# Spreading the slots' inverse roots over the partitions: four products with a broadcast root column as weights, in place of one product with diagonal blocks

## The diff under test

VectorE no longer waits for the root and no longer builds the diagonal blocks; after posting the mean squares it goes on in its list. GpSimd signals the root of these spreads on a semaphore of its own, root, on which TensorE waits. TensorE spreads the roots itself: four products, one for each 128 slots, whose stationary operand is the root column, read with stride zero as a 128 x 128 matrix, and whose moving operand is the identity. Each writes 128 columns of the same bank as before. The result in the bank is the same matrix.

```diff
-            def power(h):
+            def power(h, name="rstd_ready"):
                 ln[0] += 1
                 pool.wait_ge(sem("var_ready"), ln[0])
-                pool.tensor_tensor(rstd[h][:], ve[h][:], minus_half[:], ALU.pow).then_inc(sem("rstd_ready"), 1)
+                pool.tensor_tensor(rstd[h][:], ve[h][:], minus_half[:], ALU.pow).then_inc(sem(name), 1)
...
-                if stage in ("slots", "ctx", "ve"):
+                if stage in ("slots", "ctx"):
                     power(h)
+                elif stage == "ve":
+                    power(h, "root")
...
                     dve.wait_ge(sem("ss_ps"), q + 1)
                     dve.tensor_scalar(ve[h][:], bank(h, 0)[:, 0:TT], 1.0 / D, 1e-6, ALU.mult, ALU.add).then_inc(sem("var_ready"), 1)
-                    ln[0] += 1
-                    dve.wait_ge(sem("rstd_ready"), ln[0])
-                    for j in range(TT):
-                        ins = dve.tensor_scalar(S1[h][:].rearrange("p j d -> p (j d)")[:, j * P:(j + 1) * P], ident[:], rstd[h][:, j:j + 1], None, ALU.mult)
-                    ins.then_inc(sem("diag"), 1)
...
-                    pe.wait_ge(sem("diag"), q + 1)
-                    pe.matmul(bank(h, 1), ones[:], S1[h][:].rearrange("p j d -> p (j d)")[:, 0:T], start=True, stop=True).then_inc(sem("rsb_ps"), 1)
+                    pe.wait_ge(sem("root"), q + 1)
+                    for j in range(TT):
+                        ins = pe.matmul(bank(h, 1)[:, j * P:(j + 1) * P], rstd[h][:, j:j + 1].to_broadcast([P, P]), ident[:], start=True, stop=True)
+                    ins.then_inc(sem("rsb_ps"), 1)
```

## What the kernel has to compute

```python
for _ in range(3):                                    # NUM_ITERS
    sn = slots * rsqrt(mean(slots * slots, axis=-1) + 1e-6) * slot_norm_w
    q = sn @ Wq.T
    scores = einsum('bkd,bmd->bkm', q, k_proj) / 16
    attn = softmax(scores, axis=-2)                   # over the slots
    attn = attn / (sum(attn, axis=-1) + 1e-6)
    updates = einsum('bkm,bmd->bkd', attn, v_proj)
    slots = gru_cell(updates, slots)                  # three gates, r, z and n
```

## The kernel as it stood

| | us |
|---|---|
| median of 3 runs | 1306.93 (1305.28 to 1307.90) |
| profiled execution, its own time | 1311.5 |
| its span in the profile | 1309.7 |
| TensorE matmul busy | 1122.4 (86%) |
| TensorE weight loads busy | 884.8 (68%) |
| VectorE busy | 738.5 (56%) |
| ScalarE busy | 384.2 (29%) |
| GpSimd busy | 375.3 (29%) |

### Its profile

How to read it: one execution, slowest core, us unless ns; L and a number is a source line. 1 busy time by engine, 2 the same in 40 slices (tenths; PEclk the granted TensorE clock), 3 DMA queues, 4 the chain that set the end, 5 groups by cost and what they waited for, 6 DMA issues and landing times.

```text
span 1309.7 us, 17730 instructions
## 1 busy us (share of the span) xinstructions
PE 1122.4 (86%) x5875; PEld 884.8 (68%) x5875; DVE 738.5 (56%) x1888; ACT 384.2 (29%) x705; POOL 375.3 (29%) x312
## 2 busy tenths in 40 slices
PE   7999899898767577899999977999999749999991
PEld 5568575685656454676887835787878439998990
DVE  5576736767344435555655554445453746666664
ACT  3131230313133224234243333243332123333330
POOL 2423161322444540001111133010101464544710
PEclk8999999999898878999999989999999969999996
DMA  9001060000566643000000000000000586555416
GB/s 324 1 0 33 3 202 8 1 1 17 160 189 181 207 127 105 22 1 1 1 1 2 1 33 34 1 1 1 1 1 1 162 259 204 153 148 169 129 56 209
DMA packets 90852, 102.93 MB, mean 79 GB/s; under 512 B 18336, under 2 KB 75936, under 8 KB 90656
## 3 DMA queue, kind: packets, MB, share of 16 engines
q1 hardware_dynamic: 65920, 59.85, 15.1%
q0 software_dynamic: 20240, 36.72, 9.1%
q10 hardware_dynamic: 4624, 5.51, 1.2%
HBM read 73.31 MB, written 28.74 MB: 78 GB/s over the span
## 4 chain that ended last, share of the span: by engine, by line
PE 47%; DVE 16%; another core or an unknown queue 11%; issue 7%; DMA 6%; ACT 5%; POOL 4%; SPq 3%; DVEq 1%; POOLq 0%; ACTq 0%
PE PS L210 11%; PE PS L212 10%; PE PS L211 10%; PE PS L1710 6%; PE PS L1600 2%; POOL routed L843 2%; PE PS L1572 2%; DMA results<-y,place_of 2%; POOL rstd L836 1%; DMA split<-down_w 1%; DVE SM L1397 1%; DVE hs L588 1%; PE PS L1628 1%; DMA places<-routed 1%
## 5 line engine op out<-in xcount | busy, mean ns | idle before, releaser
L836 POOL TENSOR_TENSOR rstd<-ve,minus_half 128x4 f32<-128x4 f32 x40 | 40.5, 1013 | 359.9 <-DVE ve L1099 215.0
L535 POOL DMA_INDIRECT results<-y,place_of x80 | 78.2, 978 | 186.6 <-DVE y L624 110.4
L1484 PE MATMUL PS<-ones_bf 128*128 128x512 bf16 x393 | 105.8, 417 | 16.6 <-DMA routed<-S,dest 13.5
L210 PE MATMUL PS<-xt,split 128*128 128x256 f32 x312 | 90.8, 291 | 9.3 <-issue 6.2
L1710 PE MATMUL PS<-VP,HB 128*128 128x257 f32 x384 | 85.8, 382 | 4.4 <-DVE VP L1410 4.4
L211 PE MATMUL PS<-xt,split 128*128 128x256 f32 x312 | 89.5, 287 | 0.0
L212 PE MATMUL PS<-xt,split 128*128 128x256 f32 x312 | 89.4, 287 | 0.0
L1484 PEld LDWEIGHTS PS<-ones_bf 128*128 128x128 bf16 x393 | 39.7, 107 | 70.4 <-issue 39.4
L843 POOL DMA_INDIRECT routed<-S,dest x64 | 66.8, 1044 | 67.0 <-DVE dest L1179 49.5
L1710 PEld LDWEIGHTS PS<-VP,HB 128*128 128x128 f32 x384 | 72.5, 190 | 17.4 <-DVE VP L1410 7.3
L210 PE MATMUL PS<-split,hs 128*128 128x256 f32 x184 | 59.5, 324 | 24.1 <-DVE hs L588 23.2
(11 more groups left out here) (339 smaller groups left out, 2970.7 us busy)
## 6 DMA issues: line engine op xcount, KB each, us to landing
xg<-routed SPq DMA_DIRECT2D x42, 256.0 KB
HB<-results SPq DMA_DIRECT2D x16, 512.0 KB, 5.8
routed<-blank SPq DMA_DIRECT2D x20, 264.0 KB, 6.8
raw<-gate_w SPq DMA_DIRECT2D x8, 512.0 KB
raw<-up_w SPq DMA_DIRECT2D x8, 512.0 KB
raw<-down_w SPq DMA_DIRECT2D x8, 512.0 KB
split<-m_w POOLq DMA_DIRECT2D x12, 256.0 KB, 3.3
split<-gate_w POOLq DMA_DIRECT2D x6, 512.0 KB
```

The lines of the kernel that those rows point to most:

```text
L210: pe.matmul(out_, a[1], b[0], start=first, stop=False)
L535: pool.indirect_dma_start(out=results[m], out_offset=bass.IndirectOffsetOnAxis(ap=place_of[:, a:a + 1], axis=0), in_=w.y[:, a], in_offset= ...
L836: pool.tensor_tensor(rstd[h][:], ve[h][:], minus_half[:], ALU.pow).then_inc(sem("rstd_ready"), 1)
L1484: pe.matmul(free.rearrange("p (a b) -> p a b", b=P), ones_bf[:], ones_bf[:].unsqueeze(1).to_broadcast([P, TT, P]), start=True, stop=True)
```

## Timing with the edit

About level: a run takes 0.45% less time than it did.

| | before | after |
|---|---|---|
| median | 1307.63 us (1304.67 to 1313.71, 7 runs) | 1301.19 us (1300.48 to 1303.99, 7 runs) |
| ratio, with its 95% interval | | 0.9955 [0.9936, 0.9975] |
| span of the profiled execution | 1309.7 us | 1298.7 us |
| VectorE busy | 738.5 us | 724.2 us |
| TensorE matmul busy | 1122.4 us | 1114.3 us |

The kernel became faster by 0.45%, 5.9 us by the ratio. The two profiled executions differ by 11.0 us, but not all of that belongs to the change: the first mean squares of the recurrent stage already start 2.7 us earlier (524.01 against 526.74 us), where nothing was changed. From there to the start of the last update products of the stage it is 460.56 us before (526.74 to 987.30) and 453.49 us after (524.01 to 977.50), 7.07 us less.

A forecast was written before the change was run, and what follows sets the result against it. The prediction saw the recurrent stage held by VectorE's maxima, then exponentials, weighted values and TensorE's update products. Savings of 7.6 + 1.8 - 1 = 8.4 us gave 1298.5 us, 8 times in 10 between 1294.5 and 1302.5.

The forecast's parts named there:

- the first way: Recurrent stage, h = 1: without wait and blocks on VectorE, maxima move forward about 1.9 us in four iterations, 7.6 us.
- First iterations: First iteration of each pair: scores arrive late, the blocks were hidden under them, so nothing was counted.
- The step that was too large: third iterations: Third iterations of both pairs: counted, like the second ones, at 1.9 us each from earlier maxima.
- The step that failed: start of the second pair: Pair start, h = 0 spread in the chain: blocks fall out, 0.9 us at each of two starts, 1.8 us.
- The cost that was not there: TensorE's eight passes instead of two: about 1 us, no dearer, but 0.1 us allowed for each of twelve spreads, 1 us.
- the named way to a slower kernel, dear loads: TensorE's spreads: slow zero-stride weight loads, eight passes 2.24 us, twelve add 13.4 us, time 1311 us; slower 0.03.

## Looking back

### Why the prediction was nearly right, and where its sum was off

**The main cause.** Before, for the second sequence of a pair (h = 1), VectorE waited 1.12 us for GpSimd's root and then built four blocks in 0.87 us, between the second and the third maximum of a score bank of the first sequence. In the second and third iterations of both pairs the exponentials, the weighted values and TensorE's update products hung on that. With the change, the stretch from the mean squares of h = 1 to the update products fell from 10.83 to 8.82 us in one second iteration and from 10.82 to 8.83 in the other, and by 1.24 and 1.19 us in the third iterations: 6.4 of the 7.07 us that the recurrent stage became shorter in the two traces. With the change made for h = 1 alone the stage was 6.49 us shorter in the trace and the kernel's ratio 0.9960 [0.9940, 0.9981], against 0.9955 [0.9936, 0.9975] for the whole change.

**Two ways had to become shorter together.** From the mean squares to the update products one way goes over maxima, exponentials and weighted values, the other over root, spread and eight spins (products whose result nobody reads) in TensorE's list. With the blocks kept and only moved behind the fourth maximum, the first way became shorter and the second did not: the weighted values were done after 9.4 to 9.6 us, the update products began only after 10.67 to 10.85, nearly as before, and the kernel's ratio was 1.0004 [0.9984, 1.0024]. In that trace all four iterations ran in part at the low clock; by its own intervals an estimate for the full clock is 10.03 us, still 1.2 more than the changed kernel's 8.82. With the spread on TensorE but VectorE made to wait for the root, they took 10.05 us each, 3.3 us more in all four than in the changed kernel. The change shortens both, and now they end within 0.2 us of each other: in a second iteration the weighted values are done at 616.80 us and the update products follow the spins at 617.00. The prediction named only the first way as the cause, and it said rightly that nothing but the spread waits for the root. It didn't ask when the second way would end; that the change shortens it far enough was luck for its forecast.

**First iterations.** The prediction counted nothing there, since the last scores come too late for VectorE to lose by the wait. Measured: 7.96 us before and after in one pair, 7.97 in the other.

**The step that was too large: third iterations.** The prediction gave all four iterations 1.9 us. The second ones gave 2.0, the third ones 1.2. TensorE's granted clock had fallen in them: over the ten microseconds around such an iteration it was 0.83, and most of the score products came at 0.43 us instead of 0.23, which is the lower level, 1.2 GHz instead of 2.4. So the fourth bank was late, and VectorE, free at last, stood idle 0.72 us before the fourth maximum in the second pair and 0.67 in the first; the spread stands behind the scores in TensorE's list and was late with them. Ahead of the fall TensorE had worked through the sixteen one-column passes of the mean squares, in 1.95 us, as in the iterations where the clock stayed. With h = 1 alone changed, the low clock fell in the second pair on the second iteration (9.58 us) and the third ran at 1.00 and took 8.83 us; that ties the missing 0.7 us to the clock and not to the iteration. In the three traces in which VectorE doesn't wait for the root of h = 1 in second and third iterations and TensorE spreads it, the six iterations at full clock took 8.82 to 8.84 us and the six at the low clock 9.44 to 9.65. The kernel before had the same low clock (0.83) and paid nothing for it, since its wait and blocks covered the late bank. The prediction had asked only of the first iterations what the wait covered; the trace of before already showed the low clock in the third.

**The step that failed: start of the second pair.** The prediction took 0.9 us off at the start of both pairs, as the blocks fall out between root and spread. At the first it was 0.89 us, at the second 0.09. There VectorE, no longer held, went straight to its next work, the subtraction of two tiles in SBUF, and GpSimd's root beside it took 1.84 us instead of 1.04. With VectorE made to wait for the root at this one place, the root took 1.04 us again and the start was 12.24 us instead of 12.99. The Trainium skill, "SBUF — State Buffer", section "SBUF: two separate sides", says that VectorE and GpSimd share a port pair as an exclusive lock, which a VectorE operation "with two SBUF inputs" takes against a GpSimd operation that reads SBUF, and that the one that starts second waits. The trace agrees: the root began 0.29 us into the subtraction (795.95 against 795.66 us) and ended 0.90 us after its end (797.79 against 796.89), little less than the 1.04 us of a whole undisturbed root. Beside a third maximum, which reads a bank of PSUM and had begun 0.17 us ahead of it, the root took 1.01 us. Beside a subtraction with one operand in PSUM, at the start of the first pair, it also took 1.01 us, but there it had begun 0.05 us ahead. That the operands of the subtraction decide is thus in line with the traces; no run changed them alone.

**The cost that was not there.** The prediction allowed 0.1 us for each of twelve spreads on TensorE (1.2 us, entered as 1). Eight passes took 0.89 us of the chain where the two of the old product took 0.86; from one mean-square group to the next across an h = 0 spread it was 17.33 us against 17.29. A load of the zero-stride column took 190 ns in its record, the loads of ones 188, and the eight passes with their loads followed each other at 0.89 / 8 = 0.11 us; the named way to a slower kernel, dear loads, did not occur. The Trainium skill, "TensorE: Matmul & The Clock Gate", section "LDWEIGHTS (loading the stationary operand)", puts a load at its columns divided by 1.2, in ns; 128 / 1.2 = 107 ns is an estimate by that page. The spacing of 0.11 us agrees with it, and so do the sixteen passes of the mean squares, which move one column each and took 1.68 us of the chain, 0.105 us each; the record of a single load is longer, 190 ns.

**The sum.** Forecast: 7.6 + 1.8 - 1 = 8.4 us. The traces: 6.4 for the iterations, 1.0 for the starts, and 0.34 us lost elsewhere in the stage, 0.16 in four spreads of the first sequence (0.04 each) and 0.2 in the turn between the pairs; 7.07 us. So two terms were 1.2 and 0.8 us too large, and a cost 0.7 us too large took back part of it. The forecast time was 1298.5 us (1294.5 to 1302.5), taken from 1306.93 us for the kernel before; the measured median is 1301.19 us, and the ratio stands for 5.9 us. The profiled executions differ by 11.0 us, 3.9 more than the stage explains; these lie before and behind it, where nothing was changed.

### To carry to other kernels

An operation that waits for another engine in an in-order list costs whatever stands behind it; when you take such a wait out, follow all ways to the next common point, since the second longest takes over (here the two end within 0.2 us); moving the wait and the blocks further down VectorE's list, with TensorE's way left as it was, gained nothing (ratio 1.0004). Ask at each repetition what the wait had covered, such as a late bank at a low clock: that comes to light when it goes. And look at what the freed engine does next, and beside whom.

### What was not expected of the hardware

GpSimd's root of 128 x 4 elements took 1.84 us beside VectorE's subtraction of two SBUF tiles and 1.04 us without it. TensorE's clock fell to the lower level in some of the second and third iterations and not in others, with the same instructions in that stretch (third iteration of the second pair: 0.83 in the changed kernel, 1.00 with h = 1 alone changed). Of the four second and third iterations of the stage it was low in three in the kernel before, in two in the changed kernel, in one with VectorE waiting for the root again, and in all four with the blocks moved behind the fourth maximum. What decides that was not tried and stays open.
